# Residual loads and output stores moved from the SyncE queue to the GpSimd queue in a fused attention and ternary-FFN kernel

**Profile.** One profiled execution on the slowest core, in us unless ns is written; L12 is line 12 of the kernel. 1 busy time (PEld: TensorE's weight loads), 2 busy tenths in 40 slices (PEclk: granted clock), 3 DMA queues, 4 the chain that ended last, 5 costly groups with the idle time before them and its releaser, 6 DMA issues.

```text
span 2560.5 us, 33291 instructions; the slowest of 8 cores (2558.3 to 2560.5 us)
## 1 busy us (share of the span) xinstructions
PE 2517.5 (98%) x12180; PEld 1145.9 (45%) x12180; DVE 1282.5 (50%) x2695; ACT 483.8 (19%) x593; POOL 70.1 (3%) x124
## 2 busy tenths in 40 slices
PE   7999999999999999999999999999999999999996
PEld 3444444444444444444444444444444444444442
DVE  2213345555555555555552213555555555555555
ACT  0032121112211112211111121221111111112111
POOL 4000000000000000000000000000000000000000
PEclk9999999999999999999999999999999999999998
DMA  9942133333333343333487003333333333333332
GB/s 161 159 157 74 59 80 79 90 91 83 83 83 83 83 84 85 84 86 83 91 170 134 34 34 78 75 85 85 83 84 89 86 89 88 88 89 83 83 79 70
DMA packets 391839, 229.19 MB, mean 90 GB/s; under 512 B 338816, under 2 KB 357248, under 8 KB 391168
## 3 DMA queue, kind: packets, MB, share of 16 engines
q1 hardware_dynamic: 355712, 168.34, 28.6%
q0 software_dynamic: 27520, 41.95, 9.3%
q10 hardware_dynamic: 8448, 16.78, 1.8%
HBM read 113.78 MB, written 54.53 MB: 66 GB/s over the span
## 4 chain that ended last, share of the span: by engine, by line
PE 95%; DVE 2%; DMA 1%; ACT 1%; issue 1%; POOL 0%; DVEq 0%; ACTq 0%; SPq 0%; POOLq 0%
PE psS L343 34%; PE psO L355 33%; PE psS L318 9%; PE psS L303 8%; PE psF L366 8%; PE ps L287 2%; DMA VP<-w 1%; PE ps L329 0%; DMA out<-x 0%; ACT Pb L728 0%; DVE x L521 0%; DVE scor L467 0%; DVE attn L554 0%; POOL VP L164 0%; DVE stats L566 0%
## 5 line engine op out<-in xcount | busy, mean ns | idle before, releaser
L343 PE MATMUL psS<-XT,qtt 128*128 128x512 bf16 x4096 | 903.9, 379 | 2.4 <-DVE csb L461 1.2
L355 PE MATMUL psO<-VP,PT 128*128 128x512 bf16 x4096 | 894.5, 379 | 0.0
L343 PEld LDWEIGHTS psS<-XT,qtt 128*128 128x128 bf16 x4096 | 400.5, 98 | 485.8 <-issue 3.5
L355 PEld LDWEIGHTS psO<-VP,PT 128*128 128x128 bf16 x4096 | 400.9, 98 | 483.2
L467 DVE TENSOR_SCALAR_CACHE_REDUCE scor<-psS,csb 128x1024 f32<-128x1024 f32 x256 | 323.7, 1281 | 280.9 <-PE psS L343 263.8
L728 ACT ACTIVATE Pb<-scor,stats 128x4096 bf16<-128x4096 f32 x64 | 237.4, 3710 | 534.9 <-DVE stats L480 534.9
L554 DVE SCALAR_TENSOR_TENSOR attn<-psO,stats,r2b 128x512 f32<-128x512 f32 x128 | 96.1, 750 | 417.7 <-PE psO L355 417.1
L366 PE MATMUL psF<-wqT,aqT 128*128 128x512 fp8e4 x1024 | 233.0, 381 | 13.6 <-DMA aqT<-aqb 13.6
L303 PE MATMUL psS<-W,XT 128*128 128x512 bf16 x1024 | 224.9, 381 | 3.4 <-DVE VP L448 3.0
L318 PE MATMUL psS<-XT,Mb 128*128 128x512 bf16 x1024 | 226.3, 382 | 1.2 <-ACT GT L698 1.2
L448 DVE TENSOR_TENSOR VP<-psS,b4b 128x512 bf16<-128x512 f32 x128 | 88.2, 691 | 243.3 <-PE psS L303 243.3
(11 more groups left out here) (72 smaller groups left out, 751.2 us busy)
## 6 DMA issues: line engine op xcount, KB each, us to landing
r2b<-xt SPq DMA_DIRECT2D x64, 512.0 KB, 4.9
out<-x SPq DMA_DIRECT2D x64, 512.0 KB, 2.8
XT<-xf POOLq DMA_DIRECT2D x16, 1024.0 KB, 44.5
gts<-GT ACTq DMA_DIRECT2D x16, 1024.0 KB, 4.6
qtt<-gts POOLq DMA_DIRECT2D x64, 256.0 KB, 2.8
x<-wt SPq DMA_DIRECT2D x16, 512.0 KB, 4.2
VP<-w3t POOLq DMA_DIRECT2D x16, 128.0 KB, 16.7
VP<-w POOLq DMA_DIRECT2D x8, 256.0 KB, 11.7
```

The costliest lines, as they stand in the source:

```text
L343: mm = e.matmul(psS[:, j % 4, :], qtt[:, i % 2, c, :], XT[:, c, j * TBW:(j + 1) * TBW], start=(c == 0), stop=(c == 7))
L355: mm = e.matmul(psO[:, h, :], PT[:, t, :], VP[:, t, h * TBW:(h + 1) * TBW], start=(t == 0), stop=(t == LAST), skip_group_check=True)
```

**Starting point.**

| what | before |
|---|---|
| time, median of 3 runs | 2564.85 us (lowest 2563.48) |
| profiled execution: time, span of its slowest core | 2562.09 us, 2560.5 us |
| TensorE busy | 2517.5 us, 98% |
| VectorE, ScalarE, GpSimd busy | 1282.5, 483.8, 70.1 us |
| chain that ended last: PE share | 95% |
| granted TensorE clock | 0.995 to 0.996 on all cores |
| DMA queues q1, q0, q10: share of 16 engines | 28.6%, 9.3%, 1.8% |
| r2b load, out store, qtt load: median from issue to landing | 4.9, 2.8, 2.8 us |
| XT load: quickest and median from issue to landing | 12.8, 44.5 us |
| issue of one out store on SyncE | 0.34 us |

**Computes.**

```python
Q, K, V = x @ W1 + b1, x @ W2 + b2, x @ W3 + b3
attn = softmax(einsum('bse,bte->bst', Q, K) / sqrt(1024))
x = layernorm(x + einsum('bst,bte->bse', attn, V) @ W4 + b4)
w_scale = mean(abs(weight)) + 1e-8
w_quant = clip(round(weight / w_scale), -1, 1)
a_scale = max(abs(x), axis=-1, keepdims=True) + 1e-8
a_quant = round(clip(x / a_scale * 127, -128, 127))
x = layernorm(x + einsum('bsi,oi->bso', a_quant, w_quant) * (w_scale * a_scale / 127))
```

**Change tried.** The residual loads and the output stores are issued by GpSimd instead of SyncE. GpSimd loads the G row of tile i+1, then the residual of tile i, then stores tile i-3. At the border the XT loads of the second sequence are placed between the last stores of the first: chunk 0 at the last tile, chunk 1 after the store of tile 29, chunks 2 to 7 after the store of tile 30. The wait for all scores of the last tile ahead of chunk 1 goes; the waits on the aqT transposes stay. SyncE keeps the transposes and the reloads of W34 and M, and these now have no copy and no wait of a copy between them. The last waits for the stores move to GpSimd.

```diff
--- before.py
+++ after.py
@@ -177,18 +177,7 @@
             for k in range(4, NTB):
                 xload(0, k)
             for b in range(B):
-                if b:
-
-
-                    e.wait_ge(mm_s, 8 * (til(b, 0) - 1) + 1)
-                    xload(b, 0)
-                    e.wait_ge(mm_s, 8 * til(b, 0))
-                    e.wait_ge(xp_a, 16 * (til(b, 0) - 1))
-                    xload(b, 1)
-                    e.wait_ge(xp_a, 16 * til(b, 0))
-                    for k in range(2, NTB):
-                        xload(b, k)
-                for i in range(NST):
+                def gload(i):
                     g = til(b, i)
 
                     if i % 4 == 0:
@@ -197,6 +186,39 @@
                         e.wait_ge(mm_s, 8 * (g - 1))
                     e.dma_start(out=qtt[:, i % 2].rearrange("p c t -> p (c t)"),
                                 in_=gts[g * 128:(g + 1) * 128, :]).then_inc(ld_q[i % 2], 16)
+
+                def store(i):
+                    e.wait_ge(v_out, til(b, i) + 1)
+                    e.dma_start(out=out[rows(b, i), :], in_=x1[i % 2][:]
+                                ).then_inc(st_out[i % 2], 16)
+
+                gload(0)
+                for i in range(NST):
+                    g = til(b, i)
+                    if i < LAST:
+                        gload(i + 1)
+                    if b + 1 < B and i == LAST:
+
+                        e.wait_ge(mm_s, 8 * g + 1)
+                        xload(b + 1, 0)
+                    if g:
+                        e.wait_ge(v_at, 2 * g)
+                    e.dma_start(out=r2b[:], in_=xt[rows(b, i), :]).then_inc(ld_res, 16)
+                    if i >= 3:
+                        store(i - 3)
+                store(LAST - 2)
+                if b + 1 < B:
+
+                    e.wait_ge(xp_a, 16 * (til(b + 1, 0) - 1))
+                    xload(b + 1, 1)
+                store(LAST - 1)
+                if b + 1 < B:
+                    e.wait_ge(xp_a, 16 * til(b + 1, 0))
+                    for k in range(2, NTB):
+                        xload(b + 1, k)
+                store(LAST)
+            e.wait_ge(st_out[0], nout(til(B - 1, LAST - 1)))
+            e.wait_ge(st_out[1], nout(til(B - 1, LAST)))
 
 
         def sync_program(e):
@@ -244,25 +266,16 @@
                             e.dma_start_transpose(out=PT[:, 16 * p:16 * p + 16, :],
                                                   in_=Pb[:, 2048 * p:2048 * p + 2048]
                                                   ).then_inc(xp_p[p], 16)
-                        if g:
-                            e.wait_ge(v_at, 2 * g)
-                        e.dma_start(out=r2b[:], in_=xt[rows(b, i), :]).then_inc(ld_res, 16)
                     if b + 1 < B and i == NST:
 
                         e.wait_ge(st_m, 32)
                         e.wait_ge(mm_pv, 8 * til(b + 1, 0))
                         e.dma_start(out=Mb[:].rearrange("p c o -> p (c o)"), in_=mwh[128:256, :]
                                     ).then_inc(ld_m, 16)
-                    if i >= 3:
-                        e.wait_ge(v_out, til(b, i - 3) + 1)
-                        e.dma_start(out=out[rows(b, i - 3), :], in_=x1[(i - 3) % 2][:]
-                                    ).then_inc(st_out[(i - 3) % 2], 16)
                     if b + 1 < B and i == LAST:
 
                         e.dma_start(out=W34[:].rearrange("p c o -> p (c o)"), in_=mwh[0:128, :]
                                     ).then_inc(ld_w34, 16)
-            e.wait_ge(st_out[0], nout(til(B - 1, LAST - 1)))
-            e.wait_ge(st_out[1], nout(til(B - 1, LAST)))
 
 
         def tensor_program(e):
```

**Estimate beforehand.** TensorE was taken to bound the kernel, busy 2517.5 of 2560.5 us. Three waited-for stores at 1 to 2 us each (3 to 6 us), with at most 0.4 us back for W34, were summed as 2565 + 3, about 2568 us, range 2560 to 2577.

**Effect.** New time over old: 1.0066, so slower.

The changed kernel is slower: its quickest run took 2579.23 us against 2562.18 us of the kernel before, and the ratio is 1.0066, with a 95% interval of 1.0049 to 1.0082, some 17 us. Its median of 2798.11 us (4 runs) holds runs in which the cores of one die were granted a lower clock, and the ratio leaves those out; in some runs of the experiments two cores alone were held back by some 28 us, which widens their intervals, so the quickest run stands beside each.

The account below looks back on a forecast made before the run.

Parts of the forecast that it names:

- three stores that are waited for: At the border and in the tail: slower issue on GpSimd costs 1 to 2 us more each, 3 to 6 us in all.
- The store at the border: Border between sequences: ScalarE's 3.10 us wait for a store before overwriting x1 grows by an estimated 1 to 2 us.
- the 0.4 us that TensorE had waited for it: TensorE's wait for W34, now asked for earlier: at most 0.4 us comes back.
- The last store: End of the kernel: the very last store ends it, and its issue on GpSimd adds an estimated 1 to 2 us.
- The other store of the tail: Tail, on the chain that ends last: a store taking 4.42 us costs an estimated 1 to 2 us more.
- The XT loads: Border: six loads behind a store released at about 1339 us, not 1326; slack covers the 14 us; a stall would give 2580 us.
- The steady tiles: Tiles of about 31 us: a residual load or store landing a few microseconds later meets slack, so nothing was priced.
- The forecast way to be faster: Tail: transposes freed of copies land sooner, the two aqT waits shrink by some 6 us, to 2559 us.

**Why the prediction was wrong.**

The forecast was 3 us slower, 2568 us in a range of 2560 to 2577: three stores that are waited for (one at the border, two in the tail) were to cost 1 to 2 us more each, and the sum took the low end. The kernel became some 17 us slower, 2579.23 us in its quickest run. The direction was right; the border store and the end of the kernel were far too small in the sum.

**The main cause: two orders that SyncE had kept were lost, and each cost about 8 us.** At the border between the two sequences the 2 MB reload of W34 (fused weights, read back for the second sequence) now goes out ahead of the output store that frees x1; ScalarE waits 10.2 us for that store instead of 3.1, and through the quantisation and the attention epilogue TensorE waits 10.7 us for VP, the projected values, instead of 3.0. At the end GpSimd now waits for the last store, and its closing DRAIN, an instruction at the end of its program, stands behind that wait with 8.1 us, where before GpSimd's DRAIN ran from 2437 us, more than 100 us before the end. With W34 held until the store had landed, the quickest run of the changed kernel fell from 2579.2 to 2571.4 us; with the last two stores and the last wait on SyncE, to 2570.4; with both, to 2562.3, as the kernel before.

**The store at the border: the mis-sized term.** The prediction gave this store 1 to 2 us more, for a slower issue on GpSimd. The issue was not slow (0.54 us against 0.34) and neither was the queue: with W34 out of the way the store landed after 2.9 us. What failed was the reading of the W34 reload. The prediction saw that the reload would be asked for earlier, booked the 0.4 us that TensorE had waited for it as a gain, and put what the earlier 2 MB would do to the store at nothing, without a reason. Before, the store went out at 1288.80 us and W34 at 1289.19; that 0.4 us of order was worth more than 7 us. Issuing W34 first in the kernel before, with the stores and residual loads still on SyncE, alone cost 7.4 us. The Trainium skill (DMA: Bandwidth & Descriptors, Issuing engines are not separate DMA queues) says that DMAs of the scalar, sync and gpsimd engines run on the same 16 DMA engines and interleave. The trace agrees: from 1290 to 1299 us of the changed kernel SyncE's queue held 57.3% and GpSimd's 32.5% of the 16 engines' time, and the residual load and the store from GpSimd and the reload from SyncE landed within 1.6 us of each other.

**The last store: a term that was missing.** The prediction allowed 1 to 2 us for it. Its issue came 0.5 us later and its landing took 0.3 us more, a little less than was allowed. The 8.1 us of GpSimd's DRAIN were not in the sum, because in the kernel before they were hidden and no row of the views shows them. Moving the last waits to GpSimd in the kernel before, with no DMA moved, made the end 3 us later by a DRAIN of 3.2 us.

**The other store of the tail was sized about right.** It too was given 1 to 2 us. The stretch from the start of the last VectorE pass on x to ScalarE's overwrite of x1 grew from 5.4 to 6.3 us, by 0.9.

**The XT loads were judged right.** The prediction held that six loads of XT (the second sequence, transposed) would go out 14 us later, behind a store (13 by its rows), and still be in time. They went out at 1350.6 us instead of 1326.2, later than forecast, since the border itself had lost some 8 us, and TensorE waited for none.

**The steady tiles were judged right.** There, it said, a copy that lands a few microseconds later meets slack. TensorE's busy time from 320 to 1250 us was 929.44 us before and after, and from 1540 to 2490 us 948.72 us in both, although ScalarE now waits for a store in 58 tiles of 64 (72.8 us in all, against 16.6 in 5). That idle time of ScalarE cost nothing there.

**The forecast way to be faster did not occur.** The transposes, with no copies on their queue, were to land sooner and take some 6 us off TensorE's two waits for aqT. The median aqT transpose landed after 3.1 us before and after, and the two waits went from 13.6 to 12.7 us.

Summed over the profiled executions: about 0.5 us up to the last tile of the first sequence, 7.6 at the border, nothing in the tiles, 0.9 for the tail's store, 0.8 for the issue and landing of the last one, 8.1 for the DRAIN, and 0.9 for the last FFN product (6.1 us instead of 5.2); up to rounding that makes the 18.7 us between the spans. That product took 4.9 to 6.1 us over the eight cores of the kernel before in one profile, and 6.2 us on a core with both edits, at a time no longer than before, so this part is not put down to the change.

**What to carry to other kernels.**

When copies leave a queue, list what they had been holding back there as well as what they will wait for: an order that nobody wrote as a wait can be what keeps a small urgent store ahead of a large reload. Write such an order as a wait on the landing where it matters. And let the engine with the shortest close of its program do the last wait; look for time between the landing of the last store and the end of the span, since the views list no work there.

**What the runs showed of the hardware.**

Each engine's program in these traces closes with a DRAIN. Behind a wait, GpSimd's was 3.25 us where it had issued 120 DMAs and 8.15 us where it had issued 248, the same on all eight cores; right behind an issue it was 4.5 to 4.9 us with 120 and 8.55 us with 246. That it grows with the number of DMAs issued rests on these counts alone; what it does in that time was not measured. At the end of the kernel before, SyncE's was 0.01 us, ScalarE's 0.21, VectorE's 0.83 and TensorE's 5.2. The Trainium skill (VectorE: DVE Perf Modes, The DRAIN you can't avoid) says that the boilerplate DRAINs around a kernel are constant at about 12 ns on all five engines. Whether it means these closing ones, no run shows; of them only SyncE's agrees, and the measurement decides.

A 512 KB store landed 2.9 us after its issue on GpSimd with the 2 MB reload held back, 10.3 us with the reload issued 5.4 us ahead of it on SyncE, and 8.7 us with the reload 4.2 us ahead on the store's own queue.
